# Graph attention on one core: the leaky slope moved from VectorE to ScalarE, the masked maximum taken from PSUM, the batch loop written out

## The diff under test

VectorE's leaky pass and ScalarE's pass that adds f1 go. VectorE adds the mask to the broadcast f2 straight from PSUM, writes the masked scores to SBUF and takes the row maximum of f2 alone. ScalarE then adds f1 and takes the leaky slope in one pass in place (`Prelu`), which follows VectorE's pass instead of leading it. Since the slope is monotone, the negated maximum comes from the row maximum by two operations on 128x4 elements. The mask's value becomes a power of two. The bank of the broadcast is set free by VectorE's pass instead of ScalarE's. The loop over steps 2 to 13 is written out, with constant semaphore targets.

```diff
-MASKED = -1e30
+MASKED = -2.0 ** 100
     def steps(eng, step, drain=None):
-        for t in range(FIRST_STEP, LOOP_FROM):
-            step(t)
-        with eng.Fori(LOOP_FROM, B - 2) as t:
-            step(t)
-        for t in range(B - 2, B):
+        for t in range(FIRST_STEP, B):
             step(t)
...
             def turn(t, slot, c):
                     if has_unit(t, slot + 1):
-                        pe.wait_ge(logits_ready, 4 * (n + 1))
+                        pe.wait_ge(masked_ready, 4 * (n + 1))
...
-            def logits(t, slot, tiles=range(NT)):
+            def leaky(t, slot, tiles=range(NT)):
...
                 if tiles[0] == 0:
-                    act.wait_ge(bcast_ready, n)
...
-                    wait(act, turned, 4 * same_score_before(t, slot))
                 for i in tiles:
                     bias = f_out[:, 0, i:i + 1] if head is None else f1[:, i, head:head + 1]
-                    nc.scalar.activation(score[SCORE_BUFFER[s]][:, i, :], bcast, ACT.Identity, bias=bias)\
-                        .then_inc(logits_ready, 1)
+                    act.wait_ge(masked_ready, 4 * (n - 1) + i + 1)
+                    p = score[SCORE_BUFFER[s]][:, i, :]
+                    nc.scalar.activation(p, p, ACT.Prelu, bias=bias, alpha=SLOPE).then_inc(leaky_ready, 1)
...
             def exps(t, slot, tiles=range(NT)):
                     act.wait_ge(negmax_ready, n)
+                act.wait_ge(leaky_ready, 4 * (n - 1) + tiles[-1] + 1)
...
             def masks(t, slot, tiles):
+                if tiles[0] == 0:
+                    dve.wait_ge(bcast_ready, n)
+                    if t == FIRST_STEP and slot == 6:
+                        dve.wait_ge(halves_lo, 3)
+                    wait(dve, turned, 4 * same_score_before(t, slot))
                 for i in tiles:
-                    dve.wait_ge(logits_ready, 4 * (n - 1) + i + 1)
-                    stt(out=tile[:, i, :], in0=tile[:, i, :], scalar=SLOPE, in1=tile[:, i, :], op0=ALU.mult,
-                        op1=ALU.max).then_inc(leaky_ready, 1)
-                for i in tiles:
-                    wait_apart(dve, leaky_ready, 4 * (n - 1) + i + 1, ident_ready)
-                    ttr(out=tile[:, i, :], in0=tile[:, i, :], in1=mask[:, i, :], scale=1.0, scalar=LOWEST,
+                    ttr(out=tile[:, i, :], in0=bcast, in1=mask[:, i, :], scale=1.0, scalar=LOWEST,
                         op0=ALU.add, op1=ALU.max, accum_out=rowmax[:, s, i:i + 1]).then_inc(masked_ready, 1)
                 if i == NT - 1:
...
+                    f_row = f_out[:, 0, :] if head is None else f1[:, :, head]
                     dve.wait_ge(masked_ready, 4 * n)
-                    ts(negmax[:, s, :], rowmax[:, s, :], -1.0, None, ALU.mult).then_inc(negmax_ready, 1)
+                    stt(out=neg_logit[:, s, :], in0=rowmax[:, s, :], scalar=-1.0, in1=f_row, op0=ALU.mult,
+                        op1=ALU.subtract).then_inc(neg_logit_ready, 1)
+                    dve.wait_ge(neg_logit_ready, n)
+                    stt(out=negmax[:, s, :], in0=neg_logit[:, s, :], scalar=SLOPE, in1=neg_logit[:, s, :],
+                        op0=ALU.mult, op1=ALU.min).then_inc(negmax_ready, 1)
```

More of the change, by code:

```diff
@@ L57 @@
 OUT_SLOT = 2
-FIRST_STEP, LOOP_FROM = -1, 2
+FIRST_STEP = -1
 class Tally:
@@ L73, in after @@
         at = names.index(name) + 1
[L74 to L78, removed]
+        before = sum(self._has(s, n) for s in range(FIRST_STEP, t) for n in names)
+        return before + sum(self._has(t, n) for n in names[:at])
 def build(nc, x, adj, W_heads, a_heads, W_out, a_out, w1, b1, w2, b2, gamma, beta, L1_W, L1_b, out):
@@ L99, in exists @@
     def exists(t, offset):
-        return not isinstance(t, int) or 0 <= t + offset < B
+        return 0 <= t + offset < B
     def does_h0(t, ahead):
-        return ahead == (isinstance(t, int) and t == FIRST_STEP) and exists(t, 1)
+        return ahead == (t == FIRST_STEP) and exists(t, 1)
     def has_unit(t, slot):
@@ L111, in has_unit, with same_score_before @@
         return exists(t, UNIT_BATCH[slot])
+    def same_score_before(t, slot):
+        for back in range(1, SLOTS + 1):
+            if SCORE_BUFFER[(slot - back) % SLOTS] == SCORE_BUFFER[slot % SLOTS]:
+                return unit_no(t, slot - back)
+        return 0
     def wait(eng, sem, value):
-        if not isinstance(value, int) or value > 0:
+        if value > 0:
             eng.wait_ge(sem, value)
     def wait_apart(eng, sem, value, reached):
-        if not isinstance(value, int):
-            eng.compute_val(value)
         eng.wait_ge(reached, 1)
@@ L154, in no_heads @@
         def no_heads(t):
-            return isinstance(t, int) and t >= B
+            return t >= B
         def dh_bank(t):
@@ L203, in build @@
         rowmax = sb("rowmax", [P, SLOTS, NT])
+        neg_logit = sb("neg_logit", [P, SLOTS, NT])
         negmax = sb("negmax", [P, SLOTS, NT])
@@ L238, in build @@
         bcast_ready = sem("bcast_ready")
-        logits_ready, leaky_ready, masked_ready = sem("logits_ready"), sem("leaky_ready"), sem("masked_ready")
+        masked_ready, leaky_ready, neg_logit_ready = sem("masked_ready"), sem("leaky_ready"), sem("neg_logit_ready")
         negmax_ready, exp_done, rinv_ready, probs_ready = (
@@ L344, in gen_claim @@
                         s, at = s - 1, len(names) - 1
-                    if isinstance(s, int) and s < FIRST_STEP:
+                    if s < FIRST_STEP:
                         return
@@ L463, in broadcast @@
                     wait(pe, turned_lo, 4 * before)
-                    wait(pe, logits_ready, 4 * (n - 1))
+                    wait(pe, masked_ready, 4 * (n - 1))
                 head = HEAD_OF[slot % SLOTS]
@@ L566, in step @@
             def step(t):
-                if isinstance(t, int) and t == FIRST_STEP + 1:
+                if t == FIRST_STEP + 1:
                     pe.wait_ge(halves_lo, HALVES)
@@ L682, in logits @@
                 if tiles[0] == 0:
-                    act.wait_ge(bcast_ready, n)
-                    if isinstance(t, int) and t == FIRST_STEP and slot == 6:
-                        act.wait_ge(halves_lo, 3)
                     if head is None:
@@ L831, in later_weights @@
             def later_weights(t):
-                if isinstance(t, int) and t == FIRST_STEP:
+                if t == FIRST_STEP:
                     split_hi(3, HALVES)
@@ L840, in step @@
                 turned_hi_copy(t, 0, 3)
-                logits(t, 2, (0, 1))
+                leaky(t, 2, (0, 1))
                 later_weights(t)
                 exps(t, 1, (2, 3))
-                logits(t, 2, (2, 3))
+                leaky(t, 2, (2, 3))
                 h0_relu(t)
@@ L857, in step @@
                 elu_hi(t, 0)
-                logits(t, 3, (0, 1))
-                logits(t, 3, (2, 3))
+                leaky(t, 3, (0, 1))
+                leaky(t, 3, (2, 3))
                 elu_relu(t, 1)
@@ L871, in step @@
                 turned_hi_copy(t, 2, 3)
-                logits(t, 4, (0, 1))
-                logits(t, 4, (2, 3))
+                leaky(t, 4, (0, 1))
+                leaky(t, 4, (2, 3))
                 h1_relu(t)
@@ L887, in step @@
                 DH_hi(t)
-                logits(t, 5, (0, 1))
-                logits(t, 5, (2, 3))
+                leaky(t, 5, (0, 1))
+                leaky(t, 5, (2, 3))
                 elu_relu(t, 3)
@@ L900, in step @@
                 turned_hi_copy(t, 4, 3)
-                logits(t, 6, (0, 1))
-                logits(t, 6, (2, 3))
+                leaky(t, 6, (0, 1))
+                leaky(t, 6, (2, 3))
                 ffn_relu(t)
@@ L984, in masks @@
                 n, s = unit_no(t, slot), slot % SLOTS
+                head = HEAD_OF[s]
                 tile = score[SCORE_BUFFER[s]]
-                for i in tiles:
-                    dve.wait_ge(logits_ready, 4 * (n - 1) + i + 1)
-                    stt(out=tile[:, i, :], in0=tile[:, i, :], scalar=SLOPE, in1=tile[:, i, :], op0=ALU.mult,
-                        op1=ALU.max).then_inc(leaky_ready, 1)
-                for i in tiles:
-                    wait_apart(dve, leaky_ready, 4 * (n - 1) + i + 1, ident_ready)
-                    ttr(out=tile[:, i, :], in0=tile[:, i, :], in1=mask[:, i, :], scale=1.0, scalar=LOWEST,
+                if tiles[0] == 0:
[3 more added lines that the diff above has]
+                    wait(dve, turned, 4 * same_score_before(t, slot))
+                for i in tiles:
+                    ttr(out=tile[:, i, :], in0=bcast, in1=mask[:, i, :], scale=1.0, scalar=LOWEST,
                         op0=ALU.add, op1=ALU.max, accum_out=rowmax[:, s, i:i + 1]).then_inc(masked_ready, 1)
                 if i == NT - 1:
-                    dve.wait_ge(masked_ready, 4 * n)
-                    ts(negmax[:, s, :], rowmax[:, s, :], -1.0, None, ALU.mult).then_inc(negmax_ready, 1)
+                    if head is None:
+                        dve.wait_ge(fout_ready, 8 * t)
```

(8 more changed lines are left out.)

## The computation

```python
f1 = jnp.einsum('bhno,ho->bhn', Wh, a[:, :O])
f2 = jnp.einsum('bhno,ho->bhn', Wh, a[:, O:])
e = f1[:, :, :, None] + f2[:, :, None, :]
e = jnp.where(e > 0, e, LEAKY_ALPHA * e)          # LEAKY_ALPHA = 0.01
e = jnp.where(adj[None, None] > 0, e, NEG_INF)
attn = jax.nn.softmax(e, axis=-1)
return jnp.einsum('bhnm,bhmo->bhno', attn, Wh)
```

## Baseline

| | |
|---|---|
| median of 3 runs | 1640.32 us (1639.52 to 1644.75) |
| span of the profiled execution | 1638.4 us |
| TensorE matmul busy | 1424.5 us (87%) |
| VectorE busy | 1342.7 us (82%) |
| ScalarE busy | 1099.5 us (67%) |
| GpSimd busy | 673.4 us (41%) |
| mean granted TensorE clock | 0.963 |
| chain that ended last | TensorE 33%, VectorE 30%, issue 21%, GpSimd 6%, ScalarE 4% |

### Its profile

The page is one execution under the profiler, slowest core; times in us unless marked ns, Lnnn a source line. Parts: engine busy times, 40 slices in busy tenths (PEclk is TensorE's granted clock), DMA queues, the critical chain, the costliest instruction groups (busy, mean ns, idle before and its releaser), DMA issues.

```text
span 1638.4 us, 26697 instructions
## 1 busy us (share of the span) xinstructions
PE 1424.5 (87%) x8888; PEld 1222.5 (75%) x8888; DVE 1342.7 (82%) x2670; ACT 1099.5 (67%) x1902; POOL 673.4 (41%) x556
## 2 busy tenths in 40 slices
PE   3788989989898998989899898989989898998674
PEld 2677777878787787877778787777878787787564
DVE  7677898897979889797988979888897988888533
ACT  5667767676676767667677766767776676776331
POOL 1334454443434444343544434354443435444311
PEclk9889999999999999999999999999999999999877
DMA  5000000000000000000000000000000000000000
GB/s 173 1 14 2 13 14 14 26 13 26 13 13 13 13 26 13 23 15 13 13 13 26 13 17 22 13 13 13 26 13 16 23 13 13 1 27 1 26 22 17
DMA packets 30104, 31.70 MB, mean 19 GB/s; under 512 B 1265, under 2 KB 28913, under 8 KB 30065
## 3 DMA queue, kind: packets, MB, share of 16 engines
q1 hardware_dynamic: 30064, 31.20, 5.9%
HBM read 22.81 MB, written 8.39 MB: 19 GB/s over the span
## 4 chain that ended last, share of the span: by engine, by line
PE 33%; DVE 30%; issue 21%; POOL 6%; ACT 4%; DVEq 1%; POOLq 0%; ACTq 0%
DVE score L988 6%; DVE score L992 5%; POOL score L1273 5%; PE ps_gen L330 4%; PE ps_gen L332 4%; PE ps_gen L331 4%; PE ps_gen L512 4%; DVE probT L937 4%; PE ps_z L330 3%; PE ps_turn L369 3%; PE ps_z L332 3%; PE ps_z L331 3%; DVE value L937 2%; DVE y L1084 2%; DVE bn L942 2%
## 5 line engine op out<-in xcount | busy, mean ns | idle before, releaser
L1273 POOL TENSOR_SCALAR score<-score,rinv 128x512 f32<-128x512 f32 x320 | 318.4, 1012 | 282.1 <-DVE rinv L1003 282.1
L988 DVE SCALAR_TENSOR_TENSOR score<-score 128x512 f32<-128x512 f32 x320 | 309.4, 1006 | 4.5 <-ACT score L693 3.7
L659 ACT ACTIVATE probT<-ps_turn 128x512 fp32r<-128x512 f32 x320 | 188.1, 593 | 173.1 <-PE ps_turn L369 122.5
L369 PE MATMUL ps_turn<-ident,score 128*128 128x128 f32 x1280 | 192.7, 286 | 105.7 <-POOL score L1273 88.5
L369 PEld LDWEIGHTS ps_turn<-ident,score 128*128 128x128 f32 x1280 | 157.4, 147 | 143.2 <-POOL score L1273 49.7
L992 DVE CUSTOM_DVE_ANT_0 score<-score,mask 128x512 f32<-128x512 f32 x320 | 260.4, 848 | 0.0
L1286 POOL TENSOR_TENSOR zT<-elu,zT 128x1024 fp32r<-128x1024 f32 x64 | 159.7, 2495 | 234.8 <-ACT zT L659 234.8
L937 DVE TENSOR_TENSOR probT<-ps_turn,probT 128x512 fp32r<-128x512 f32 x320 | 217.7, 684 | 43.7 <-ACT probT L659 40.4
L712 ACT ACTIVATE score<-score,negmax 128x512 f32<-128x512 f32 x320 | 227.2, 715 | 20.9 <-DVE negmax L996 20.9
L330 PE MATMUL ps_z<-probT,value 128*128 128x512 f32 x512 | 216.8, 423 | 12.3 <-DVE elu L1018 9.7
L332 PE MATMUL ps_z<-probT,value 128*128 128x512 f32 x512 | 203.2, 397 | 0.0
(11 more groups left out here) (144 smaller groups left out, 3497.2 us busy)
## 6 DMA issues: line engine op xcount, KB each, us to landing
xin<-in_x SPq DMA_DIRECT2D x16, 512.0 KB, 3.5
xres<-in_x SPq DMA_DIRECT2D x16, 512.0 KB, 3.5
out<-h1f SPq DMA_DIRECT2D x16, 512.0 KB, 2.9
score<-in_L_gnn_W_heads SPq DMA_DIRECT2D x2, 512.0 KB, 5.7
score<-in_adj SPq DMA_DIRECT2D x1, 1024.0 KB, 10.9
score<-in_L_gnn_W_out SPq DMA_DIRECT2D x1, 1024.0 KB, 13.4
elu<-in_L_gnn_a_heads SPq DMA_DIRECT2D x1, 512.0 KB, 7.6
h1f<-in_L_gnn_a_heads SPq DMA_DIRECT2D x1, 512.0 KB, 8.7
```

Source lines behind the costliest of these rows:

```text
L369: last = nc.tensor.transpose(ps_turn[:, c % 2, i * P:(i + 1) * P], p[:, i, c * P:(c + 1) * P], ident[:, :])
L659: return nc.scalar.activation(dst, src, ACT.Copy)
L988: stt(out=tile[:, i, :], in0=tile[:, i, :], scalar=SLOPE, in1=tile[:, i, :], op0=ALU.mult, op1=ALU.max).then_inc(leaky_ready, 1)
L1273: nc.gpsimd.tensor_scalar(p, p, rinv[:, s, i:i + 1], 1.0, ALU.mult, ALU.mult).then_inc(probs_ready, 1)
```

## Forecast, written ahead of the run

TensorE, busy 87.7 of 95.8 us a step, was taken as the bound, its 8.1 us idle as all that could be won. Winning 5.0 us over about 15.5 steps, 78 us, gave 1562 us, range 1525 to 1605 us.

## Measured

Faster: a run takes 7.9% less time than it did.

The changed kernel takes 1509.46 us (median of 4 runs, 1508.67 to 1510.24) against 1641.07 us of the kernel before (median of 4 as well): a ratio of 0.9207, 95% interval 0.9195 to 0.9218, so 7.9% faster, about 130 us. The profiled execution spans 1508.5 us.

What follows compares the result with a forecast made beforehand.

Steps and rivals of the forecast that it cites:

- the ceiling: TensorE's idle time per batch step, 8.1 of 95.8 us, was taken as all that the change could win.
- The loop: Writing out the loop over steps should matter little, since TensorE's waits show no gap at the loop's turn.
- The sizes on VectorE: Leaky pass gone (309 us), masked maximum from PSUM about 50 us less; VectorE from 83 to roughly 63 us a step.
- The one long wait: TensorE's 3.6 us wait per step for GpSimd's normalised scores: 1 us by earlier reciprocal, 1.8 us by faster normalising, 2.8 won.
- The other waits: TensorE's other 4.5 us of idle time per step, mostly short waits for VectorE; half was taken as won.
- The sum: Gains on the long wait and half the other idle time: 5.0 us a step, over about 15.5 full steps 78 us.
- The way to the other side: ScalarE waits 2.5 us per unit for masked tiles, delaying TensorE: 7 us a step lost against 5 won, about 1670 us; slower 0.06.

## Afterwards

### Why the prediction was right in its direction and wrong in its size

The main cause of the 130 us is that VectorE's leaky pass left the chain that feeds TensorE. With the slope moved into ScalarE's pass and nothing else of the change, beside the written-out loop, the kernel took 1500.22 us against 1637.82 us with the loop alone written out: 137 us by that one move. The forecast had this cause and the direction right, and forecast 78 us instead of 130 because two terms of its sum were wrong: the ceiling of what can be won, and the share of the short waits.

- **The loop.** It was said to matter little. The kernel before with only its loop written out took 1637.82 us against 1642.07 us, 0.25% (0.14 to 0.35%). Right.
- **The sizes on VectorE.** A pass with one PSUM input was taken at 684 ns; the masked maximum measured 683 ns, and VectorE's step 62.68 us where about 63 us was forecast. The sizes were right, but the comparison with 848 ns for two SBUF inputs was read as the price of the inputs; where no GpSimd instruction overlaps them, those passes took 680 ns in the kernel before, so what was won is the collision.
- **The one long wait.** TensorE waited 3.6 us a step for normalised scores; the forecast took 2.8 us off, by a reciprocal 1 us earlier and GpSimd's four tiles at 2.69 instead of 4.52 us. The tiles took 2.71 us, they were done 2.9 us earlier in the step (6.06 instead of 8.96 us after the start of GpSimd's `xres` pass), and 0.44 us of the wait was left, where the forecast left 0.8. Right. It was worth less by itself than it looks: where the slope alone moved and the maximum still read two SBUF inputs, 1.2 us of the wait was left, and that kernel was the fastest.
- **The other waits: mis-sized.** Of the other 4.5 us of idle time per step half was taken as won, without a row that gave the half. All idle time of TensorE fell from 8.07 us (95.76 - 87.69) to 1.98 us a step; without the 0.44 us left of the long wait the others came to 1.5 us, so 2.9 us, two thirds, were won instead of 2.2. Most were waits for VectorE, 3.7 us a step before and 0.9 us after; 0.6 us of what is left is new, the wait for the broadcast's bank, which VectorE now sets free.
- **The ceiling: wrong.** "Its 8.1 us of idle time is all that this change can win per step" took busy time as fixed. The step became 8.2 us shorter with 1.98 us of idle time left, since TensorE's busy time for the same matmuls fell from 87.69 to 85.58 us. In the step before, the 3.6 us wait was followed by at least 2.95 us at a granted clock of 0.50, 1.2 instead of 2.4 GHz, while the mean of the step, 0.98, was passed over as "nearly full". The same transposes and projections took 1.46 us less after the change (1.87 instead of 3.33 us to the ninth projection matmul), where TensorE had idled 0.44 us and the clock read 1.00; so about 1.5 of the 2.1 us are this dip. What the other 0.6 us are was not isolated.
- **The sum.** 5.0 us a step over 15.5 steps gave 78 us. Measured are 6.1 us of idle time and 2.1 us of busy time a step. Twelve full steps in the middle won 97.5 us (1051.2 against 1148.7 us), and the stretches ahead of them and behind them the other 32 us, so 15.5 steps was near. The step that failed most is the ceiling: over the whole span TensorE's busy time, which the sum took as fixed, fell by 33.0 us (from 1424.5 to 1391.5), of the 53 us by which 1562 us was missed. Most of the rest is the short waits and the long one, 6.1 instead of 5.0 us a step.
- **The way to the other side.** With ScalarE behind VectorE, ScalarE was feared to stand 2.5 us per unit (one head of one batch) and to cost TensorE 7 us a step. It does stand: 10.8 us a step, 2.2 us per unit. But TensorE's idle time fell to 1.98 us a step all the same. Where the slope alone moved and ScalarE still led, the kernel took 1500.22 us against 1509.46 us, so the maximum from PSUM and the reversed order together cost about 9 us rather than winning any. The fear had substance: with one more VectorE pass of 128x512 per tile, whose result nobody reads, put into the changed kernel, it took 1703.38 us.

Was it the pass's own time, or its collisions with GpSimd, where a VectorE pass over two SBUF inputs and GpSimd at work at once slow each other? Both. In the changed kernel one added VectorE pass of 128x512 per tile cost 194 us with one PSUM input, and 294 us with two SBUF inputs, where its mean rose from 683 to 950 ns and GpSimd's normalising tile from 726 to 843 ns. In the old order, with later waits, a leaky pass with one PSUM input made the kernel 64 us quicker (1641.15 against 1704.66 us) than one with two SBUF inputs, out of the 204 us that the slower of them stood above the kernel without a leaky pass (1500.22 us). So in these two settings about a third of what such a pass costs is collision; the rest is its time and place in the chain, with the longer hold of the broadcast's bank in it. How the 137 us of the old pass divide was not shown: there the bank was not held for it. The Trainium skill, "SBUF — State Buffer", section "SBUF: two separate sides", has it that a VectorE pass with two SBUF inputs and a GpSimd operation that reads SBUF lock one shared port pair from each other for a whole instruction. The runs agree in the effect, 950 against 683 ns for two forms that differ only in where their inputs lie, and two leaky tiles took 3.48 us beside a GpSimd pass of 2.41 us and 1.28 us with GpSimd idle. That it is a lock on ports no run here shows.

ScalarE's switch between the slope and the exponential needed no table load: the trace shows one in the whole span, as many as in the kernel before.

```profile
L729 ACT ACT_TABLE_LOAD x1 | 1.3, 1283 | 0.7 <-PEq L1331 0.7
```

The Trainium skill, "ScalarE activation tables: per-element evaluation and per-set limits", section "What a function is on this engine", says that two functions in one set need no switch, while two sets are one load of 1283 ns apart. The trace agrees with the first, as the slope and the exponential alternate behind a single load, and that load lasts 1283 ns. A switch between sets is in no run here.

### What to carry to other kernels

When an engine that feeds the bottleneck is nearly as busy as the bottleneck itself (here 83.35 of 95.8 us against 87.73), taking work off it can win more than the waits that name it: two thirds of the short waits went here, and some busy time with them. Count what the waits do to the clock: idle time is no ceiling where the granted clock falls after a wait, so read the clock of the stretch behind each long wait before a gain is bounded. And treat a reversed order of two engines as a change of its own, with its own buffers to set free: here the slope's move alone took 1500.22 us and the slope's move with the order reversed 1509.46 us, though the new leader was busy for only 62.68 of 87.56 us. A busy share does not tell what a pass costs; where it stands in the chain does: one more VectorE pass per tile left VectorE less busy (73.38 us a step) than in the kernel before, and the kernel slower (1703.38 us).

### What the runs showed of the hardware that was not expected

- A wait of 3.6 us on TensorE was followed by at least 2.95 us at a granted clock of 0.50; one of 0.44 us at the same place by a clock of 1.00. With more idle time per step the same 556 matmul records cost more busy time: 85.58 us at a mean clock of 1.00, 87.69 at 0.98, 89.43 at 0.97.
- A pass of VectorE over two SBUF inputs and GpSimd's tile slow each other: 950 and 843 ns, against 683 and 726 ns when VectorE's pass reads one input from PSUM. The same kind of pass takes 681 ns where no GpSimd instruction overlaps it (116 of 320 leaky tiles of the kernel before; the others 1190 ns).
- The leaky slope on ScalarE costs no more than the pass it replaces: 694 ns from PSUM with the slope against 693 ns without it, where the slope alone moved. In the changed kernel, in place from SBUF, it takes 712 ns.
